# Four completion semaphores instead of two for the layernorm transposes of an attention and FFN layer

## The edit

The transposing DMA into LNXT names its slot by the chunk number modulo 4 rather than modulo 2. The buffers (XB, LNC, PQ) and all instructions and their order stay as they are. The unit of chunk c-2 is recorded right behind the transpose of chunk c.

```diff
                 P.dma("y", lambda y, c=c, b=b: y.dma_start_transpose(
                     AP(LNXT, c * 128, [[KC * N, 128], [N, 16], [1, 128]]),
                     AP(LNC[b], 0, [[E, 128], [128, 16], [1, 128]])),
                     reads=[f"lnc{b}"],
                     writes=[f"lnxT/{kc}/{c}" for kc in range(KC)],
-                    slot=f"lnxTd{b}")
+                    slot=f"lnxTd{c % 4}")
                 if c >= 2:
                     uq0[c - 2]()
             for th in uq0[MC - 2:]:
                 th()
```

## What the kernel has to compute

```python
x = L0_attn_x                                   # (8, 2048, 2048) f32
x = x + _layernorm(_L0_attn_ref(_layernorm(x), w_qkv, w_out, ln_scale, ln_bias))
x = x + _layernorm(_L0_ffn_ref(_layernorm(x), weight, bias))

# _L0_attn_ref: 16 heads of 128
q, k, v = jnp.split(x @ w_qkv, 3, axis=-1)      # then reshaped to heads
q, k = layernorm(apply_rope(q)), layernorm(apply_rope(k))
a = jnp.tril(jnp.einsum('bhnd,bhmd->bhnm', q, k) ** 4)
out = jnp.einsum('bhnm,bhmd->bhnd', a / a.sum(-1, keepdims=True), v)
return out @ w_out
# _L0_ffn_ref: x @ (sign(weight) * mean|weight| per row).T + bias
```

## The kernel as it stood

| | |
|---|---|
| time, median of 2 runs | 2627.08 us (2624.69 to 2629.47) |
| profiled execution | 2634.56 us; span of its slowest core 2633.0 us |
| spans of the 8 cores | 2585.2 to 2633.0 us |
| busy share of the span: PE, DVE, ACT | 63%, 39%, 46% |
| LNC of chunk 3 written, of chunk 15 written | 113.5 us, 359.9 us |
| PE busy between 100 and 200 us, 200 and 300 us | 22.05 us, 23.91 us |
| granted clock, 100 to 200 us, 200 to 300 us | 0.61, 0.59 |
| DMA share, 100 to 200 us, 200 to 300 us | 0.26, 0.28 |
| PE idle before the projection's matmuls, ended by the DMA LNXT<-LNC | 305.9 us, 14 times |

### Profiler output for the unedited kernel

One profiled execution on the slowest core, in us unless ns is written; L12 is line 12 of the kernel. 1 busy time (PEld: TensorE's weight loads), 2 busy tenths in 40 slices (PEclk: granted clock), 3 DMA queues, 4 the chain that ended last, 5 costly groups with the idle time before them and its releaser, 6 DMA issues.

```text
span 2633.0 us, 32830 instructions; the slowest of 8 cores (2585.2 to 2633.0 us)
## 1 busy us (share of the span) xinstructions
PE 1647.5 (63%) x8960; PEld 864.6 (33%) x8960; DVE 1033.5 (39%) x3723; ACT 1199.8 (46%) x2849; POOL 169.8 (6%) x212
## 2 busy tenths in 40 slices
PE   0112147877897788778977887647764650089880
PEld 0001024444454445444544454323321220034330
DVE  1122244554555455545555555420222225203346
ACT  1122216667667766676667666761221123112232
POOL 2000000000000000000000000000000001000000
PEclk9855568877987789778877897658876775589995
DMA  8623341541555145514551453195455555754654
GB/s 104 88 72 78 88 51 17 81 60 28 74 81 76 20 67 81 81 20 62 81 81 23 59 81 57 30 179 162 112 130 141 124 130 134 225 156 128 182 156 146
DMA packets 428805, 246.50 MB, mean 94 GB/s; under 512 B 403776, under 2 KB 403776, under 8 KB 418384
## 3 DMA queue, kind: packets, MB, share of 16 engines
q0 software_dynamic: 159312, 177.26, 31.3%
q1 hardware_dynamic: 269312, 67.14, 15.8%
HBM read 160.47 MB, written 58.72 MB: 83 GB/s over the span
## 4 chain that ended last, share of the span: by engine, by line
PE 31%; ACT 18%; DMA 18%; DVE 16%; issue 12%; SPq 4%; POOL 1%; ACTq 0%; DVEq 0%; POOLq 0%
PE PQ L320 21%; ACT S2B L442 9%; DMA APJ<-APJT 5%; DMA LNXT<-LNC 4%; DMA YTM<-YTT 4%; PE PC L805 3%; PE PB L678 3%; DMA XB<-xb 2%; PE PS L435 2%; ACT S4B L445 2%; SPq L688 2%; PE PV L460 2%; DVE O L717 1%; DVE BS L703 1%; DVE CS L831 1%
## 5 line engine op out<-in xcount | busy, mean ns | idle before, releaser
L320 PE MATMUL PQ<-WH,LNXT 128*128 128x384 bf16 x4096 | 753.2, 342 | 319.2 <-DMA LNXT<-LNC 305.9
L320 PEld LDWEIGHTS PQ<-WH,LNXT 128*128 128x128 bf16 x4096 | 410.6, 102 | 618.9 <-issue 386.3
L435 PE MATMUL PS<-QFM,KFM 128*128 128x512 bf16 (+3 forms) x640 | 269.3, 437 | 220.9 <-ACT S2B L442 203.1
L445 ACT ACTIVATE S4B<-S2B 128x512 bf16<-128x512 bf16 (+3 forms) x640 | 362.0, 566 | 58.7
L350 ACT ACTIVATE P4S<-QR 128x128 f32<-128x128 f32 x512 | 153.5, 300 | 458.6 <-DVE QR L341 458.4
L678 PE MATMUL PB<-ATK,LNXT 128*128 128x512 bf16 x1024 | 246.9, 407 | 163.8 <-ACT APJT L684 132.1
L805 PE MATMUL PC<-LX,LNXT 128*128 128x512 bf16 x1024 | 230.3, 388 | 169.7 <-DMA LX<-lnx2t_sc 143.7
L442 ACT ACTIVATE S2B<-PS 128x512 bf16<-128x512 f32 (+3 forms) x640 | 328.9, 514 | 1.3 <-PE PS L435 1.0
L460 PE MATMUL PV<-VPAD,S4B 128*128 128x129 bf16 x2176 | 285.4, 276 | 49.7 <-DVE S4B L449 45.0
L460 PEld LDWEIGHTS PV<-VPAD,S4B 128*128 128x128 bf16 x2176 | 208.9, 121 | 140.0 <-issue 117.6
L326 DVE TENSOR_TENSOR T<-PQ,CT 128x256 f32<-128x256 f32 x256 | 107.8, 421 | 328.8 <-PE PQ L320 326.8
(11 more groups left out here) (87 smaller groups left out, 1108.2 us busy)
## 6 DMA issues: line engine op xcount, KB each, us to landing
XB<-xb POOLq DMA_DIRECT2D x32, 1024.0 KB, 10.0
WH<-wqkv POOLq DMA_DIRECT2D x48, 512.0 KB, 11.2
out_sc<-O POOLq DMA_DIRECT2D x16, 1024.0 KB, 4.2
O1R<-out_sc POOLq DMA_DIRECT2D x16, 1024.0 KB, 9.3
out<-OC POOLq DMA_DIRECT2D x16, 1024.0 KB, 5.9
XB<-fw POOLq DMA_DIRECT2D x16, 512.0 KB, 15.0
attnt_sc<-AFM POOLq DMA_DIRECT2D x16, 512.0 KB, 4.4
swt_sc<-XB POOLq DMA_DIRECT2D x16, 512.0 KB, 12.0
```

The lines of the kernel that those rows point to most:

```text
L320: P.op("t", lambda t, m=m, kc=kc, par=par, b=b: t.matmul(PQ[b][:, 0:384], LNXT[:, kc * N + m * 128: kc * N + m * 128 + 128], WH[par][:, kc ...
L435: par=par: t.matmul(PS[pb_][:, 0:nj], KFM[par][:, j * 128:(j + 1) * 128], QFM[par][:, i * 512 + s0:(i + 1) * 512], start=True, stop=True),
L445: P.op("s", lambda s, jb=jb, j2=j2, nj=nj: s.activation(S4B[jb][:, 0:nj], S2B[j2][:, 0:nj], ACTF.Square), reads=[f"s2{j2}"], writes=[f"s4{ ...
```

## Forecast, written ahead of the run

Load loop, DMA work and a three-chunk loop were to bound the first stage at 8.7 us a chunk: last LNC near 208 instead of 359.9, so 2627 - 152 = 2475; forecast 2477 us, 8 times in 10 between 2455 and 2510.

## Timing with the edit

Faster: a run takes 6.3% less time than it did.

The changed kernel takes 2472.69 us in the median of 11 runs, against 2632.79 us in 10 runs of the kernel before. The ratio is 0.9372 (95% interval 0.9351 to 0.9393), so by the ratio it is 6.3% faster, about 165 us. The medians, which lie 160 us apart, include a few runs in which one die was granted a lower clock; the ratio leaves them out.

A forecast was written before the change was run, and what follows sets the result against it.

The forecast's parts named there:

- one-chunk loop: First stage, before the change: transpose 6.99, PE 5.12, rotary and square about 1.6, normalization 6.4; 20.4 us a chunk.
- The load loop: First stage, two XB buffers: issue about 1, landing 7.7, normalization 6.4; 15 us per two chunks, 7.5 each.
- over three chunks: First stage, remaining loop of transpose, matmuls, rotary work and normalization: (8.1 + 5.1 + 1.6 + 6.4)/3, about 7 us a chunk.
- The estimate of 8.7 us a chunk: First stage's new pace: three limits lie together and nearly full DMA engines stretch landings, so 8.7 us a chunk.
- 8 us of work a chunk: First stage, DMA limit: transposes 4.3 us and loads at most 4 us each chunk, some 8 us together.
- The start of the pace: Chunk 3's LNC expected at about 104 us instead of 113.5, its rotary predecessor waiting only for the slow first transpose.
- The shift of what follows: After the first stage: everything shifts whole by the 152 us gained up to the last LNC, 2627 to 2475 us.
- The rival: First stage: overlapping loads and transposes stretch to 28 us or more, about 18 us a chunk, 2587 us; within 2% 0.04.

## Looking back

### Why the prediction was right, and where it missed

**The main cause.** The gain came from the value of one wait. With two slots, the matmuls of chunk c-2 also waited for the transpose of chunk c. Because the engines run in order, VectorE then held the normalization of chunk c+1 back behind the rotary work of those matmuls. That made one loop of transpose, matmuls, rotary work and normalization, 20.5 us a chunk; without it the cores ran at 7.6 to 9.7. Put back alone, with four slots kept, this wait brought the kernel from 2472.69 us to 2634.32 us (one run); taken away alone, with two slots kept, by recording the matmuls ahead of the transpose, it gave 2468.09 us. The number of semaphores has no measurable effect of its own.

**The loop and its way out.** The prediction read the 20.4 us as a chain of members (transpose, matmuls, rotary work, normalization) and said that transpose and matmuls leave the one-chunk loop. The runs bear it out: in the changed kernel the chain that ended last runs mostly through the loads of x instead. (The members as stated, 6.99, 5.12, 1.6 and 6.4, add to 20.1; the remaining 0.3 is gaps between them, 0.25 of it between the landing and the first matmul.) A wait reaching one chunk back, which spreads the same 21 to 22 us over two chunks, ran at 10.3 to 10.9 us a chunk and took 2500.84 us.

**The load loop.** With two buffers for x, a load must wait until the chunk two before has been normalized. The prediction priced this loop at 15 us per two chunks, 7.5 each, from a load landing in 7.7 us. Core 3, whose loads landed so, ran at 7.6 us. The loop of transpose (8.1 us, the median landing in the kernel before), matmuls, rotary work and normalization over three chunks, about 7 us by the prediction, lay below it, and no run shows it by itself.

**The estimate of 8.7 us a chunk.** The prediction expected the stage to run at 8.7 us a chunk. The slowest core took 9.7, the best 7.6. The value lay among them by luck, as its reason was only half right. It took the engines to be nearly full at 8 us of work a chunk and stretched the landings a little for that. But on core 3 the two queues kept the engines busy for 79.4% of 50 us, at 7.6 us a chunk: 6.0 us a chunk, not 8. The kernel before shows the same between 200 and 300 us (a DMA share of 0.28 at 20.5 us a chunk is 5.7 us); the 8 took in the start of the stage, where packets are stretched. What the runs showed instead is that a core runs for a while with long landings: transposes in flight together with loads beside them, packets of 82 ns instead of 25, landings of 21 us. With a third buffer for x this spread, and the kernel took 2512.5 us; with three buffers and one transpose at a time it took 2455.45 us, and the transposes of the slowest core landed after 6.6 us in the median between 100 and 150 us.

**The start of the pace.** The prediction expected chunk 3's LNC (its normalized values) to be written at about 104 us; on the slowest core it was written at 97.2. That gained 7 us where the pace lost 12. The last LNC came at 213.5 us instead of the expected 208.

**The shift of what follows.** Up to the last LNC 146.4 us were gained on the slowest core, where 152 were expected. The prediction let the rest follow whole, and more was gained. Between the last LNC and the scaling of QFM 12.7 us came on top. For some 5.5 of them the change is the cause, which the prediction missed: 16 matmuls (4.12 us) follow the last transpose instead of 48, as the wait no longer keeps three units for the end. The chain of the kernel before:

```profile
364.45 9.60 PE PQ L320 x48
```

The other 7.3 are the landing of the transpose QFM, 5.0 us instead of 12.35 on this core. They are not shown to come from the change: over the eight cores this landing took 5.0 to 12.35 us before and 5.0 to 8.2 after. Of the last 10 us, behind the attention, 7.2 lie within what cores of one kernel differ by. The prediction also started from 2627 us, the median of two runs, where ten runs gave 2632.79; and its sum of 2475 became a forecast of 2477. That 2477 stands so close to 2472.69 us is therefore partly luck: a slower pace, an earlier start and gains behind the stage cancel.

**The rival.** The way to the other side that the prediction named was that loads and transposes stretch one another's landings to 28 us throughout, for 2587 us. Stretched landings exist (up to 28.8 us on the slowest core), but in the changed kernel they last for part of the stage only: from 150 us on that core's loads landed after 8.0 us. The prediction tied them to the weight loads, and that is wrong. In the kernel before, the weight loads ahead of the stage were issued by 13.6 us and took at most 38.0 us to land, so none was in flight between 60 and 100 us, when landings of 19.7 (loads) and 20.7 us (transposes) were already seen.

### What to carry to other kernels

When a wait counts the uses of a shared semaphore, look at what has been counted by the time the reader is recorded: record the reader ahead of the next use, or give each DMA in flight its own semaphore. Price such a wait by the loop that it closes through in-order engines, divided by the chunks that the loop spans, not by the idle time of the engine that waits. Before a buffer is added to feed a loop, look at what its transfers will overlap with: here the third load buffer, with transposes free to overlap, cost 1.6% (some 6 us of it by the edit's own added waits), and together with one wait more between the transposes it cost nothing.

The Trainium skill, "DMA: Bandwidth & Descriptors", section "Why a DMA increments its semaphore by 16 and not by 1", says that two DMAs in flight on one semaphore can satisfy a count before the earlier one has fully landed. In this kernel that can't arise with two slots: transpose c shares its slot with transpose c-2, and LNC's two buffers hold chunk c back until transpose c-2 has landed. No run here shows the hazard itself.

### What the runs showed of the hardware that was not expected

- Transposes overlapping each other and loads can lower what the DMA engines move: 8183 transpose packets and 4.19 MB of loads in 50 us on core 5, 12792 and 7.27 MB on core 3 in the same execution, with queue shares of 83.4% and 37.0% against 40.5% and 38.9%. By the Trainium skill, "DMA: Bandwidth & Descriptors", section "Queues, rings and completion order", an engine takes turns between the queues that have work, packet by packet. The shares on core 5 sum to more than 100%, so packets of both queues are in progress at once there; that does not decide it, and no run here shows the turns themselves.
- The long landings come and go. Every core of both kernels begins the stage with them, two transposes and two loads in flight: the second transpose landed after 20 to 27 us on all eight. The kernel before leaves them as its wait spaces the chunks out; core 5 of the changed kernel left them near 145 us, and its loads landed after 8.0 us between 150 and 200 us. Why some cores of the changed kernel leave early and others late, or fall back, stays open. With one transpose at a time the odd cores still ran at 9.1 to 9.2 us a chunk and the even ones at 7.4 to 8.4. The odd cores are also the slower ones in the kernel before (2621.9 to 2633.0 us against 2585.2 to 2604.2), where chunks are 20 us apart. Whether something besides a core's own transfers plays a part was not tested.
- The pace didn't carry through to the end in full: with three buffers and one transpose at a time the last LNC of the slowest core began at 188.3 us, with two buffers at 197.2 us, but the kernels took 2455.45 and 2457.24 us. By the scaling of QFM the lead was down to 5.9 us (222.2 against 228.1); the third buffer's added waits stretch the 32 writes of QN in between from 8.4 to 14.8 us. At the end of these two cores it was 3.8 us.
